# Dividing the cross-attention probabilities by their row sums after the product with the values

### What is the reference?

```python
def _div_clamp_fp8(x, scale):
    y = jnp.clip(x.astype(jnp.float32) / scale, -FP8_MAX, FP8_MAX)
    y = y.astype(jnp.bfloat16).astype(jnp.float32)
    return _fp8_roundtrip(y)
def _gqa(q, k, v):
    scale = 1.0 / np.sqrt(q.shape[-1])
    scores = jnp.einsum('bsghd,btgd->bghst', q, k) * scale
    p = jax.nn.softmax(scores, axis=-1)
    return jnp.einsum('bghst,btgd->bsghd', p, v)
core = _gqa(q, k, v).reshape(b, s, nh * d)
xout = _gqa(qx, kx, vx).reshape(b, s, nh * d)
cat = jnp.concatenate([core, xout], axis=-1)
catq = _div_clamp_fp8(cat, proj_smooth)
return jnp.einsum('bsi,oi->bso', catq, wproj) * (proj_in_scale * proj_w_scale)
```

### What was edited?

For the cross heads VectorE no longer multiplies the 1601 exponentials of a row by the reciprocal of their sum. It writes a 128 x 128 diagonal matrix with the reciprocals (`diag`). The transposes wait for the exponentials alone, and the product with the values is of numbers that are not yet divided. Behind each finished cross product TensorE adds two matmuls of a matrix of ones with `diag`, whose result, in the other half of the bank pO, has the reciprocal of each query in every row. ScalarE copies the product to `fraw` (float32), and VectorE multiplies it by the second half of pO into `fq`, which now is what frees pO for a cross head. The self heads stay as they were.

```diff
--- before.py
+++ after.py
@@ -191,6 +191,8 @@
         pT_self = sb("pT_self", [P, HPG, ST, S])
         mx, nmx = sb("mx", [P, 2, 4]), sb("nmx", [P, 2, 4])
         rsum, rinv = sb("rsum", [P, 2, 4]), sb("rinv", [P, 2, 4])
+        fraw = sb("fraw", [P, 2, S])
+        diag = sb("diag", [P, 2 * HPG, P])
         fq = sb("fq", [P, 2, S], BF16)
         fbf, fm = sb("fbf", [P, 2, S], BF16), sb("fm", [P, 2, S], BF16)
         fsum = sb("fsum", [P, S])
@@ -269,6 +271,7 @@
 
         max_ready, exp_done, p_ready = sem("max_ready"), sem("exp_done"), sem("p_ready")
         fq_in, fq_ready, cat_ready = sem("fq_in"), sem("fq_ready"), sem("cat_ready")
+        diag_ready = sem("diag_ready")
 
         abs_ready, abs_scaled, fac_ready = sem("abs_ready"), sem("abs_scaled"), sem("fac_ready")
         tern_made, syn_ready, wout_ready = sem("tern_made"), sem("syn_ready"), sem("wout_ready")
@@ -622,7 +625,10 @@
                     if k >= 2:
 
                         act.wait_ge(fq_ready, k - 1)
-                    copy(fq[:, k % 2, :], pO[:, 0:S], cat_scale[:, g, h:h + 1]).then_inc(o_free, 1)
+                    if h < 2:
+                        copy(fq[:, k % 2, :], pO[:, 0:S], cat_scale[:, g, h:h + 1]).then_inc(o_free, 1)
+                    else:
+                        copy(fraw[:, k % 2, :], pO[:, 0:S], cat_scale[:, g, h:h + 1])
                     act.drain().then_inc(fq_in, 1)
 
             def ternary(w, which, stages):
@@ -856,8 +862,10 @@
             def turn(U, which):
 
                 u, b = U % UNITS, U % 2
-                if which == 0:
-                    pe.wait_ge(p_ready, U + 1)
+                if which == 0 and u == 0:
+                    pe.wait_ge(p_ready, U // UNITS + 1)
+                if which == 0 and u > 0:
+                    pe.wait_ge(exp_done, U + 1)
                 for c, (lo, hi) in enumerate(chunks(u)):
                     if c // 2 != which:
                         continue
@@ -890,6 +898,12 @@
                         i = product(pO[:, s0 * P:s1 * P], [(v32[0:tile_rows(t), g % VALUES, t, :],
                                                             pT_cross[0:tile_rows(t), h - 2, t, s0 * P:s1 * P])
                                                            for t in tiles], first=part != HALF[1], last=part != HALF[0])
+                        if part not in (HALF[0], TILE[0]):
+
+                            pe.wait_ge(diag_ready, 2 * HPG * g + 2 * (h - 2) + ST)
+                            for s in range(ST):
+                                i = pe.matmul(pO[:, S + s * P:S + s * P + P], ones[:], diag[:, 2 * (h - 2) + s, :], start=True, stop=True,
+                                              skip_group_check=True)
                     if part not in (HALF[0], TILE[0]):
                         i.then_inc(o_full, 1)
 
@@ -1225,10 +1239,16 @@
                 dve.wait_ge(exp_done, U + 1)
                 dve.reciprocal(rinv[:, b, 0:n], rsum[:, b, 0:n])
                 dve.drain()
-                for v in range(n):
-                    part = xp[:, b, v * S:v * S + S] if u == 0 else xp[:, b, 0:T]
-                    i = ts(part, part, rinv[:, b, v:v + 1], ALU.mult)
-                i.then_inc(p_ready, 1)
+                if u == 0:
+                    for v in range(n):
+                        part = xp[:, b, v * S:v * S + S]
+                        i = ts(part, part, rinv[:, b, v:v + 1], ALU.mult)
+                    i.then_inc(p_ready, 1)
+                else:
+
+                    if U > UNITS:
+                        dve.wait_ge(o_full, 4 * (U // UNITS - 1) + (u - 1) // 2 + 3)
+                    ts(diag[:, u - 1, :], ident[:], rinv[:, b, 0:1], ALU.mult).then_inc(diag_ready, 1)
 
             def take_turned(U, which):
                 u = U % UNITS
@@ -1248,9 +1268,12 @@
 
             def quantise(U, late):
 
-                for _ in finished_at(U, late):
+                for g, h in finished_at(U, late):
                     k = seen.next(fq_in) - 1
                     dve.wait_ge(fq_in, k + 1)
+                    if h >= 2:
+                        dve.tensor_tensor(fq[:, k % 2, :], pO[:, S:2 * S], fraw[:, k % 2, :], ALU.mult).then_inc(o_free, 1)
+                        dve.drain()
                     if k >= 2:
                         dve.wait_ge(cat_ready, k - 1)
                     ts(fbf[:, k % 2, :], fq[:, k % 2, :], FP8_MAX, ALU.min, -FP8_MAX, ALU.max)
```

### What did one profiled run look like?

One profiled execution on the slowest core, in us unless ns is written; L12 is line 12 of the kernel. 1 busy time (PEld: TensorE's weight loads), 2 busy tenths in 40 slices (PEclk: granted clock), 3 DMA queues, 4 the chain that ended last, 5 costly groups with the idle time before them and its releaser, 6 DMA issues.

```text
span 693.1 us, 10446 instructions; the slowest of 8 cores (683.0 to 693.1 us)
## 1 busy us (share of the span) xinstructions
PE 559.9 (81%) x3314; PEld 406.4 (59%) x3314; DVE 531.7 (77%) x1326; ACT 355.5 (51%) x676; POOL 311.9 (45%) x371
## 2 busy tenths in 40 slices
PE   0869998987798898889789888898988887876525
PEld 0336776565675676667567666676775675622222
DVE  4883766689989988988998998886695927379655
ACT  1543343364755655755665574674676374435520
POOL 2050232427536716734844752673672725334450
PEclk9968999698999999999999999999999989899968
DMA  7001020002002002000200200100253000000000
GB/s 205 14 0 62 1 92 1 1 1 91 1 1 91 1 1 92 2 1 12 80 1 1 92 0 1 32 1 1 70 183 121 1 1 0 1 0 1 0 0 16
DMA packets 5750, 22.14 MB, mean 32 GB/s; under 512 B 1216, under 2 KB 2368, under 8 KB 4288
## 3 DMA queue, kind: packets, MB, share of 16 engines
q1 hardware_dynamic: 5312, 21.41, 9.1%
q10 hardware_dynamic: 384, 0.07, 0.1%
HBM read 21.21 MB, written 0.26 MB: 31 GB/s over the span
## 4 chain that ended last, share of the span: by engine, by line
DVE 32%; PE 18%; issue 18%; DVEq 12%; POOLq 9%; ACT 4%; POOL 3%; DMA 2%; ACTq 1%; SPq 0%
DVE xp L1098 5%; PE pM L777 4%; DVEq L1218 4%; PE pS L971 3%; PE pS L777 3%; PE pT L956 3%; PE pO L777 3%; ACT xp L603 3%; DVE w16m L1193 2%; DVE fm L1098 2%; DVE wblk L1148 2%; DMA stage<-w_small 2%; DVE bnst_k L1204 2%; DVEq L1191 2%; DVE mx L1217 1%
## 5 line engine op out<-in xcount | busy, mean ns | idle before, releaser
L777 PE MATMUL pO<-pT_cross,v 128*128 128x256 f32 (+3 forms) x442 | 101.5, 385 | 0.0
L777 PEld LDWEIGHTS pO<-pT_cross,v 128*128 128x128 f32 (+1 forms) x442 | 82.8, 203 | 10.1
L869 PE MATMUL pT<-ident,xp 128*128 128x128 f32 (+1 forms) x480 | 70.2, 288 | 22.0 <-DVE xp L1098 20.8
L777 PE MATMUL pS<-kx,qk 128*128 128x512 f16 (+1 forms) x384 | 78.7, 359 | 6.4 <-POOL kx L426 5.2
L559 ACT ACTIVATE nat<-pM,gsp 128x256 f32<-128x256 f32 x82 | 36.3, 462 | 91.2 <-PE pM L777 89.2
L603 ACT ACTIVATE xp<-pS,nmx,expscale 128x1601 f32<-128x1601 f32 x32 | 54.0, 1688 | 42.9 <-DVE nmx L1098 42.3
L869 PEld LDWEIGHTS pT<-ident,xp 128*128 128x128 f32 (+1 forms) x480 | 58.1, 148 | 27.5 <-DVE xp L1098 23.4
L777 PEld LDWEIGHTS pS<-kx,qk 128*128 128x128 f16 x384 | 37.6, 105 | 49.0 <-issue 11.5
L1217 DVE TENSOR_REDUCE mx<-pS 128x1 f32<-128x1601 f32 x32 | 58.1, 1815 | 8.1 <-PE pS L777 8.0
L913 PE MATMUL pS<-bd_sb,ident 128*128 128x512 f32 x88 | 46.9, 660 | 19.9 <-DVEq L1516 11.7
L777 PE MATMUL pM<-w16m,ctx_space 128*128 128x256 f16 (+1 forms) x456 | 56.8, 273 | 0.5
(11 more groups left out here) (251 smaller groups left out, 1231.0 us busy)
## 6 DMA issues: line engine op xcount, KB each, us to landing
wraw<-wg SPq DMA_DIRECT2D x8, 1024.0 KB, 5.9
wraw<-wp SPq DMA_DIRECT2D x8, 512.0 KB, 6.9
nat<-factors SPq DMA_DIRECT2D x1, 2048.0 KB, 8.1
nat<-ctx_t SPq DMA_DIRECT2D x2, 800.5 KB, 9.6
w16m<-wsyn SPq DMA_DIRECT2D x1, 1024.0 KB, 6.2
w16m<-wout SPq DMA_DIRECT2D x1, 1024.0 KB, 9.1
stage<-w_small SPq DMA_DIRECT2D x1, 512.0 KB, 14.4
wraw<-w_small SPq DMA_DIRECT2D x2, 256.0 KB, 9.7
```

The costliest lines, as they stand in the source:

```text
L777: i = pe.matmul(o, a, b, start=first and n == 0, stop=last and n == len(pairs) - 1, skip_group_check=lax)
L869: i = pe.transpose(pT[c % 2][0:m, (t - lo) * P:(t - lo) * P + P], xp[:, b, at:at + m], ident[:])
```

### How fast was the old version?

| | before |
|---|---|
| median of 3 runs | 693.31 us (692.35 to 697.99) |
| the profiled execution | 695.07 us, span 693.1 us on the slowest core |
| TensorE busy | 559.9 us, 81% of the span |
| VectorE busy | 531.7 us, 77% |
| ScalarE busy | 355.5 us, 51% |
| GpSimd busy | 311.9 us, 45% |
| chain that ended last | VectorE 32%, its queue 12%; TensorE 18%; issue 18%; GpSimd's queue 9% |
| granted TensorE clock, mean of the 8 cores | 0.902 to 0.946 |

### Did it help?

Run time went down by 3.0%.

| | before | after |
|---|---|---|
| median | 693.24 us (692.35 to 697.99, 4 runs) | 673.28 us (671.18 to 676.67, 4 runs) |
| the profiled execution | 695.07 us, span 693.1 us | 671.18 us, span 669.4 us |
| TensorE busy | 559.9 us | 547.9 us |
| VectorE busy | 531.7 us | 506.7 us |
| ScalarE busy | 355.5 us | 355.5 us |

The ratio is 0.9703, with a 95% interval of 0.9642 to 0.9764: 20 us faster, as a round sum.

The account below looks back on a forecast made before the run. VectorE was taken to set the attention's pace, TensorE close behind; 693.3 - 25 (VectorE work saved in eight groups) + 5 (late release of pO) = 673 us, between 660 and 688 us in 8 cases of 10.

Parts of the forecast that it names:

- 25 us of work saved on VectorE: In the attention, 3.1 us of VectorE work less per group, 25 us in eight groups.
- 5 us of new waiting: Value products and the transposes behind them wait for VectorE to free pO: 0.6 us a group, 5 us in all.
- VectorE's work sets the pace in the attention: In one attention group of 56 us VectorE is busy for 50.4 us, TensorE close behind with 48.9 us.
- The work taken and added: Per group on VectorE: four 128x1601 multiplications, 5.4 us, go; four diagonals and two products, 2.3 us, come; 3.1 us left.
- What a microsecond of it is worth: The 3.1 us a group taken from VectorE was counted in full as time, 25 us in eight groups.
- ScalarE's float32 copy: ScalarE writes float32 for bfloat16 in the cross heads, taken as free.
- full in two of the five steps: At r = 1 and 2 TensorE is full and may become what VectorE waits for; no size given.
- TensorE's four extra matmuls of a group: Four float32 128x128 matmuls, 0.27 us each, 1.1 us a group; slack from the earlier transposes gives back about as much.
- The late release of pO: Value products must wait for VectorE to free pO after a cross head; charged 0.6 us a group, 5 us in all.
- The feared stall of 2 us twice a group: Strongest other way: late pO stalls full TensorE, which then sets the pace; 8 x 4 us against 25 us gives 700 us.
- Sum for the steady groups: Each attention group: 3.1 us saved on VectorE less 0.6 us charged for pO being freed late.
- The last group: The eighth attention group, counted like the others: 3.1 us saved less 0.6 us charged.

### Why was the prediction right, and where its terms were off?

The kernel went from 693.24 to 673.28 us; the forecast was 673 us, by 25 us of work saved on VectorE less 5 us of new waiting. Direction and size were right, and so was the main step, that VectorE's work is what pays. The agreement to the microsecond is luck: the charge of 5 us stood for a wait that cost nothing, and happened to be as large as what is lost because a microsecond taken from VectorE is not a whole microsecond of time. "The seven groups" are those from the first to the eighth self-attention maximum, in the median of the eight cores of one execution.

- **That VectorE's work sets the pace in the attention: right, and the main cause.** With the 128x1601 multiplications put back on VectorE, into a tile that nobody reads and nobody waits for, the kernel took 708.75 us, and the seven groups 398.6 us, against 368.0 us with the change and 385.6 us before. With only the wait put back (the transposes waiting for VectorE's diagonal) they took 368.7 us, and with work and wait back 399.1 us. The gain is work taken from VectorE, and the wait taken from TensorE is worth nothing here: where TensorE waited 16.6 us for the diagonal, its idle time was 61.2 us, for 61.1 us without that wait.
- **The way from this work to the time: in part open.** The prediction looked at VectorE alone. The multiplications also held up GpSimd: it was busy for 204.9 us of the seven groups before, 195.4 us after, and 202.5 us with the multiplications put back. TensorE waited for what GpSimd had normalised for 7.7 us before, not at all after, and for 13.9 us with the multiplications put back. The experiments put both back at once, so how much of the gain came over GpSimd is not shown.
- **The work taken and added: forecast 5.4 - 2.3 = 3.1 us per group, measured 3.2 us.** With the whole division left out, VectorE was busy for 302.6 us in the seven groups, for 338.0 us before and 315.8 us after: 5.1 us less per group, and 1.9 us of it back by the additions. The single terms were off: a 128x128 diagonal took 0.55 us in the mean, not 0.35, a product 0.40 us, not 0.47, 3.0 us per group in their own rows. The diagonals got longer beside GpSimd, while other VectorE instructions got shorter (on one core the one that writes `fbf` took 0.32 us in the mean, for 0.42 us with the division left out), so the busy time grew by less than these rows. ScalarE's float32 copy took 0.47 us, as the bfloat16 one did, so it was free as assumed.
- **What a microsecond of it is worth: counted in full, measured at about four fifths (17.6 us of time for 22.2 us of VectorE).** This term was missing. The prediction named its reason (TensorE, full in two of the five steps, may become what VectorE waits for) and charged nothing for it. In the seven groups, with the large multiplications and with what the change added, each in or out:

| multiplications | additions | VectorE busy | length |
|---|---|---|---|
| out | out | 302.6 us | 359.1 us |
| out | in (the kernel after) | 315.8 us | 368.0 us |
| in | out (the kernel before) | 338.0 us | 385.6 us |
| in | in | 353.2 us | 398.6 us |

The additions cost 8.9 us for 13.2 us of VectorE (0.67) where the multiplications are out, and 13.0 us for 15.2 us (0.86) on top of them. The multiplications cost 26.5 us for 35.4 us (0.75) alone and 30.6 us for 37.4 us (0.82) on top of the additions. So the fuller VectorE was, the more of its work was time. With the division left out, TensorE's products held 31% of the chain of waits in two groups of one core, for 10% before. TensorE's four extra matmuls of a group cost nothing that shows: with them alone, and the division otherwise left out, the groups took 358.5 us.
- **The late release of pO: 0.6 us per group charged, nothing found.** This step failed. The value products do come behind VectorE's product, but with the bank freed by ScalarE the groups took 369.1 us, no less than the 368.0 us. The feared stall of 2 us twice a group did not come: in the kernel after, TensorE's value products wait for VectorE's product three to five times in seven groups, 1.3 to 2.3 us in all, depending on the core. With the multiplications put back the same wait was 10 us, up to 2.2 us at a time; what it cost there was not tried.
- **Sum for the steady groups: forecast 3.1 - 0.6 = 2.5 us each, measured 17.6 / 7 = 2.5 us.** The measured one is 3.8 us for the division left out (26.5 / 7) less 1.3 us for the additions (8.9 / 7).
- **The last group: forecast 2.5 us like the others, measured 1.1 us.** VectorE was busy for only 36 of 59 us there before the change, for about 48 of 55 us in a steady group, so less of its work would be time. That is argued, not tried.
- **Behind the attention: forecast nothing, measured 5.4 us in the profiled executions** (117.2 to 111.8 us in the median of the cores). Most of this goes with the granted clock: the two cores of before that had 0.92 took 113.2 us, and those with 0.91 to 0.92 after took 111.7 to 112.6 us. It isn't shown to come from the change: the stretch took 112.8 us on one core and 120.1 us on another of one and the same kernel. Without it, the change is worth 17.6 + 1.1 = 18.7 us.

In the groups the clock rose from 0.94 to 0.97 before to 0.98 to 1.00 after. It did not come from the early start of the transposes: with the wait put back it was 0.98 to 1.00 on six cores as well. What the rise is worth is not separated from the rest. Before, a core at 0.94 took 387.4 us and one at 0.97 took 384.9 us; by these two I estimate about 2 of the 17.6 us.

### What carries over to other kernels?

Where one engine sets the pace and another is close behind, taking work from the first pays at a falling rate: here the same added work cost 0.86 us of time for a microsecond of VectorE when that was fullest, and 0.67 us when it was least full. Before you price a new wait, ask whether the engine would have been idle anyway: 16.6 us of waiting for the diagonal added nothing to TensorE's idle time, since they took the place of other waits. And cut the span at fixed instructions before comparing variants: by the totals the additions cost 5 us (668.34 against 673.28 us), where the seven groups showed 9 us, hidden in part by an unrelated stretch.

### What did the runs show of the hardware?

**A small VectorE instruction can take six times its time beside GpSimd.** The 28 diagonals of 128x128 in the seven groups took 0.29 us in the shortest and median case and up to 1.88 us (the times are the shortest, median and longest in ns):

```profile
L1112 DVE TENSOR_SCALAR diag<-ident,rinv x28: 285/289/1881, 142.3 to 493.7; 128x128 f32<-128x128 f32 x28
```

The one of 1.57 us, from 259.46 to 261.03 us, began while GpSimd worked on an instruction of 128x1280 (258.63 to 260.96 us), and ended right behind it. So it was with all 13 diagonals that took longer than 0.3 us: each ended 0.07 to 0.09 us behind the GpSimd instruction that was running when it began. In the kernel before, at the same place, the timeline has the multiplication of 128x1601 between two such GpSimd instructions:

```profile
262.34 2.33 POOL L417 TENSOR_TENSOR nat<-nat,mv_q 128x1280 f32<-128x1280 f32 x1
...
264.11 1.41 DVE L1098 TENSOR_SCALAR xp<-xp,rinv 128x1601 f32<-128x1601 f32 x1
...
264.82 2.89 POOL L419 TENSOR_TENSOR nat<-nat,rstd_n 128x1280 f32<-128x1280 f32 x1
```

The multiplication took 1.41 us, for 1.05 us where it was alone (at 142.04 us, for one); it began before the first GpSimd instruction was over, and ended 0.85 us behind it. The second GpSimd instruction took 2.89 us, for the 2.33 us of the same instruction in the kernel after, where the multiplication is gone. The Trainium skill, page "SBUF — State Buffer", section "Who interferes with whom", says that VectorE in its two-port modes and GpSimd share a pair of ports, held by whoever issues first for a whole instruction while the other blocks. The trace agrees for the diagonal, which ended 0.07 us behind the GpSimd instruction. So a short instruction of VectorE isn't priced by its size where GpSimd is busy; in the mean these cost 0.55 us for 0.29.

**TensorE's clock stood between its two levels for a long stretch.** Behind the attention the granted clock was 0.81 for most of the stretch on some cores, and 1.00 (2.4 GHz) on others, in the same execution, with the same instructions. Rows of the kernel before follow; the third number from the end is the granted clock, and the one behind the length is TensorE's busy time. Core 0:

```profile
624.00:628.00 4.00, 3.69 (x7) 1.13 (x6) 3.34 (x6) 2.48 (x4) 1.71 (x8) 0.81 0.00 0
628.00:632.00 4.00, 3.33 (x7) 1.23 (x6) 3.74 (x5) 2.25 (x4) 1.83 (x8) 0.81 0.01 2
```

Core 7:

```profile
624.00:628.00 4.00, 3.28 (x8) 1.06 (x6) 3.74 (x5) 2.30 (x4) 1.83 (x8) 1.00 0.00 0
628.00:632.00 4.00, 2.56 (x6) 0.97 (x6) 3.69 (x6) 2.25 (x5) 1.84 (x8) 1.00 0.00 0
```

What that is worth shows in the kernel with the work put back, in the whole stretch behind the attention, on core 0 and on core 4:

```profile
582.80:702.90 120.10, 89.78 (x238) 47.14 (x236) 78.40 (x123) 45.76 (x70) 48.09 (x123) 0.73 0.01 2
```
```profile
582.30:695.10 112.80, 72.42 (x238) 37.98 (x236) 78.43 (x123) 45.74 (x70) 47.60 (x123) 0.91 0.01 2
```

The 238 matmuls are the same; TensorE is busy for 89.8 us at 0.73 and 72.4 us at 0.91, and the stretch is 7.3 us longer. What puts a core into one or the other stays open: no experiment was made on it, and the cores of one execution differ.
